# New call orders in the first three groups and a rearranged end of a decoder-layer kernel

**Trace summary.** The page is one execution under the profiler, slowest core; times in us unless marked ns, Lnnn a source line. Parts: engine busy times, 40 slices in busy tenths (PEclk is TensorE's granted clock), DMA queues, the critical chain, the costliest instruction groups (busy, mean ns, idle before and its releaser), DMA issues.

```text
span 400.6 us, 6583 instructions; the slowest of 8 cores (397.7 to 400.6 us)
## 1 busy us (share of the span) xinstructions
PE 385.3 (96%) x2367; PEld 296.9 (74%) x2367; DVE 351.8 (88%) x545; ACT 335.1 (84%) x444; POOL 51.6 (13%) x70
## 2 busy tenths in 40 slices
PE   4988999989999999999999999999999999999996
PEld 4846787668777867778777877787777877777665
DVE  3569799879999999999999999999999999997374
ACT  1268999989999889999799879987999899976435
POOL 2023111110210112011111111011201400112000
PEclk9999999999999999999999999999999999999999
DMA  7999999999999999999999699998999899599301
GB/s 185 297 330 342 331 344 341 310 347 337 340 337 346 341 346 332 330 344 321 322 337 349 246 300 329 352 354 262 311 337 355 268 307 347 229 236 331 130 2 46
DMA packets 18324, 119.69 MB, mean 299 GB/s; under 512 B 2838, under 2 KB 3489, under 8 KB 4215
## 3 DMA queue, kind: packets, MB, share of 16 engines
q1 hardware_dynamic: 16994, 118.05, 88.2%
q0 software_dynamic: 864, 1.07, 1.3%
q10 hardware_dynamic: 434, 0.15, 0.2%
HBM read 118.62 MB, written 0.63 MB: 298 GB/s over the span
## 4 chain that ended last, share of the span: by engine, by line
PE 61%; DMA 16%; ACT 8%; DVE 6%; issue 6%; SPq 1%; DVEq 0%; ACTq 0%
PE proj L424 27%; DMA raw<-in_w 16%; PE acc L501 14%; PE t_pre L523 4%; PE y_ps L603 3%; ACT w_hi L919 2%; PE proj L501 2%; PE t_pre L405 1%; DVE w_lo L1294 1%; PE seg_ps L589 1%; PE proj L814 1%; PE acc L878 1%; PE t_mix L578 1%; ACT L982 1%; SPq L303 1%
## 5 line engine op out<-in xcount | busy, mean ns | idle before, releaser
L1294 DVE TENSOR_TENSOR w_lo<-raw,w_hi 128x2048 fp32r<-128x2048 f32 x48 | 108.3, 2289 | 0.7 <-ACT w_hi L921 0.5
L921 ACT CAST w_hi<-raw 128x2048 fp32r<-128x2048 f32 x48 | 91.3, 1912 | 3.4 <-DMA raw<-in_w 3.4
L1284 DVE SCALAR_TENSOR_TENSOR w_lo<-raw,gnw,w_hi 128x1024 fp32r<-128x1024 f32 x64 | 79.1, 1293 | 1.1 <-ACT w_hi L912 1.1
L424 PE MATMUL proj<-w_hi,h_hi 128*112 128x512 f32 x192 | 79.6, 415 | 0.0
L424 PE MATMUL proj<-w_lo,h_hi 128*112 128x512 f32 x192 | 75.7, 394 | 0.0
L424 PE MATMUL proj<-w_hi,h_lo 128*112 128x512 f32 x192 | 75.4, 393 | 0.0
L912 ACT ACTIVATE w_hi<-raw,gnw 128x1024 fp32r<-128x1024 f32 x64 | 70.1, 1149 | 2.0 <-DMA raw<-in_w 2.0
L1379 DVE SCALAR_TENSOR_TENSOR conv<-t_pre,par,conv 128x111 f32<-128x111 f32 (+2 forms) x240 | 59.6, 325 | 6.3 <-ACT conv L959 6.2
L501 PE MATMUL acc<-w_hi,y_hi 128*112 128x512 f32 x112 | 45.7, 408 | 0.9 <-DVE y_lo L1412 0.9
L383 POOL TENSOR_TENSOR skip<-hid,rows 112x512 f32<-112x512 f32 x16 | 21.4, 1340 | 188.4 <-ACT hid L973 188.4
L501 PE MATMUL acc<-w_lo,y_hi 128*112 128x512 f32 x112 | 44.1, 394 | 0.0
(11 more groups left out here) (225 smaller groups left out, 592.1 us busy)
## 6 DMA issues: line engine op xcount, KB each, us to landing
raw<-in_w SPq DMA_DIRECT2D x108, 1024.0 KB, 17.0
raw<-in_ctx_t SPq DMA_DIRECT2D x1, 1504.0 KB, 16.7
raw<-in_ctx_n SPq DMA_DIRECT2D x1, 1500.0 KB
raw<-in_w SPq DMA_DIRECT2D x1, 512.0 KB, 12.2
decay<-in_x SPq DMA_DIRECT2D x2, 224.0 KB, 4.3
hid<-in_ffn_bias POOLq DMA_DIRECT2D x1, 448.0 KB, 10.1
out_x<-base SPq DMA_DIRECT2D x1, 224.0 KB, 2.4
out_x<-base SPq DMA_DIRECT2D x2, 112.0 KB, 1.9
```

Source lines behind the costliest of these rows:

```text
L424: mm = pe.matmul(dst, l[:, k, :], w(u)[:, cols(j)], start=first and j == 0 and n == 0, stop=last and j == len(k_tiles) - 1 and n == 2)
L921: nc.scalar.copy(hi_of(u)[:], raw_slot(u)).then_inc(hi_done, 1)
L1284: a = stt(lo_of(u)[:, c], raw_slot(u)[:, c], gnw[:, t:t + 1], hi_of(u)[:, c].bitcast(F32), ALU.mult, ALU.subtract)
L1294: tt(lo_of(u)[:], raw_slot(u), hi_of(u)[:].bitcast(F32), ALU.subtract).then_inc(lo_done, 1)
```

**Old kernel.**

| | before |
|---|---|
| median of 3 runs | 402.87 us (402.78 to 403.26) |
| the profiled execution: its own time | 402.4 us |
| the profiled execution: span of the slowest core | 400.6 us |
| TensorE (PE) matmuls busy | 385.3 us, 96% |
| VectorE (DVE) busy | 351.8 us, 88% |
| ScalarE (ACT) busy | 335.1 us, 84% |
| GpSimd (POOL) busy | 51.6 us, 13% |
| DMA, mean over the span | 299 GB/s |
| granted TensorE clock, mean of each core | 0.996 to 1.000 |

**Reference program.**

```python
# x: 112 x 1024, ctx: 375 x 1024 for one core
def mamba(x, norm_w, in_proj_w, conv_w, conv_b, dt_bias, A_log, Dp, gnorm_w, out_proj_w):
    h = x * rsqrt(mean(x * x) + EPS) * norm_w
    gate, hBC, dt = split(h @ in_proj_w.T)             # 8192, 8192 + 2 * 1024, 128
    hid, B, C = split(silu(causal_conv(hBC, conv_w, conv_b)))
    dt = softplus(dt + dt_bias)
    A = -exp(A_log) * dt
    M = (C @ B.T per group) * exp(segsum(A))           # one chunk: S = 112 < 128
    y = M @ (hid * dt) + Dp * hid
    yg = y * silu(gate)
    y = yg * rsqrt(mean(yg * yg per group) + EPS) * gnorm_w
    return x + y @ out_proj_w.T

def attention(q, ctx):
    return softmax(q @ ctx.T) @ ctx

def ffn(x, weight, bias, gate_w, in_scale, out_scale):
    r = softmax(x @ gate_w.T)
    return (x * (r @ in_scale)) @ sign(weight).T * (r @ out_scale) + bias

x = x + mamba(layernorm(x), ...)
x = x + attention(layernorm(x), ctx)
x = x + ffn(layernorm(x), ...)
```

**Patch.**

- On all engines the lists of calls of groups 0, 1 and 2 are in a new order; the calls themselves are the same, and groups 3 to 7 keep theirs.
- The attention's second product is formed in three parts too. ScalarE, which already copied the context rows once to sum them, now writes their high part in that copy; GpSimd takes the low part in three subtractions of 125 x 1024; VectorE takes the low part of the turned probabilities. A quarter then has nine matmuls in place of three.
- The feed-forward units are loaded, signed and multiplied in the order 0, 2, 1, 3: the first 512 output columns are finished before the others begin, and the others are finished 256 columns at a time. ScalarE takes the signs of units 0 and 2 ahead of the exponential of the softmax, and of 1 and 3 behind the copy of the probabilities.
- The three transposes of the context sums stand ahead of the turning of x1 on TensorE, and one small scaling on VectorE moves ahead of the scaling of the feed-forward input.

```diff
--- before.py
+++ after.py
@@ -53,6 +53,7 @@
 QUARTER = HALF // 2
 PIECES = [(0, 2), (2, 4), (4, 6), (6, 8)]
 ROWS = 32
+FFN_ORDER = [0, 2, 1, 3]
 STORES = [(0, HALF), (HALF, HALF + QUARTER), (HALF + QUARTER, D)]
 SPARE_HI = 2
 WARM_START, WARM_H = 6, 3
@@ -278,11 +280,14 @@
 
         stream_t, centred = conv[:, 0:KD, :], h_all[:]
         ctx_sum, minus_mean_1, ctx_sum_rows = sb("ctx_sum", [P, CK])[0:LC, :], small[:, 49:50], acc[1][0:S, 0:LK]
-        unread = w_hi[place[N_MIX] % RING_HI][0:LC, 0:D]
+        def ctx_part(ring, c):
+
+            return ring[(len(split_units) + c // 2) % len(ring)][0:LC, c % 2 * D:(c % 2 + 1) * D]
+
+        prob_hi, prob_lo = y_hi[0:LC, 0:CK, :], y_lo[0:LC, 0:CK, :]
         gate_sum, minus_mean, logits = small[:, 40:40 + NE], small[:, 48:49], small[:, 32:32 + NE]
         diag_mean, mean_row = y[:, 0:S], acc[0][:, P:P + S]
         prob = gate[:, 0:LK]
-        prob_t = gate_rows[0:LC, HALF:HALF + CK * S].rearrange("p (c i) -> p c i", c=CK)
         tall_route, bias, out_scale = gate_rows[:, HALF + CK * S:HALF + (CK + 1) * S], hid, skip
         wide_exp = y[:, 2 * P:3 * P]
 
@@ -310,9 +315,9 @@
                 sp.dma_start(tall_scales[0][ROWS * n:ROWS * n + NE, lo * P:hi * P], scales_d[:, lo * P:hi * P]).then_inc(scales_in, 16)
             for h in range(2):
                 sp.dma_start(half(tall_scales[1], h)[ROWS * h:ROWS * h + NE, :], half(scales_d[:, D:], h)).then_inc(scales_in, 16)
-            for f in range(N_FFN):
-                sp.wait_ge(lo_done, splits(N_MIX - RAW + 4 + f))
-                sp.dma_start(ffn_slot(f), w_d[N_MIX + f]).then_inc(w_in[(c0 + 4 + f) % RAW], 16)
+            for n, f in enumerate(FFN_ORDER):
+                sp.wait_ge(lo_done, splits(N_MIX - RAW + 4 + n))
+                sp.dma_start(ffn_slot(n), w_d[N_MIX + f]).then_inc(w_in[(c0 + 4 + n) % RAW], 16)
             for n, (lo, hi) in enumerate(STORES):
                 sp.wait_ge(f_done, n + 1)
                 sp.dma_start(out[:, lo:hi], base[:, lo:hi]).then_inc(stored, 16)
@@ -391,6 +396,11 @@
 
             pool.wait_ge(y_added, 2 * G)
             pool.dma_start(bias[:], bias_d).then_inc(bias_in, 16)
+            for c in range(CK):
+                pool.wait_ge(ctx_summed, c + 1)
+                pool.wait_ge(unit_done, N_MIX - RING_LO + 1 + c // 2)
+                nc.gpsimd.tensor_tensor(ctx_part(w_lo, c), ctx_rows[:, c, :], ctx_part(w_hi, c).bitcast(F32), ALU.subtract)\
+                    .then_inc(ctx_low, 1)
             for n, col, count in ((2, 2, 4), (3, 4, 10)):
                 pool.wait_ge(tail_ln, count)
                 nc.gpsimd.tensor_scalar(small[:, 5:6], small[:, 1:2], EPS, None, ALU.add).then_inc(eps_added, 1)
@@ -477,6 +487,14 @@
                 pe.wait_ge(x1_done, 3 + n)
                 lo, hi = LAST_PARTS[n]
                 turn(x1_banks[n], lambda t: base[:, lo + t * P:lo + (t + 1) * P], (hi - lo) // P, S, S).then_inc(x1_turned, 1)
+
+            def turn_sums():
+
+                pe.wait_ge(ctx_summed, CK)
+                pe.wait_ge(x1_done, 2)
+                for c in range(CK):
+                    mm = pe.transpose(ctx_sum_rows[:, c * LC:(c + 1) * LC], ctx_sum[:, c:c + 1].broadcast_to([LC, S]), ident[0:LC, 0:LC])
+                mm.then_inc(sums_turned, 1)
 
             def project_out(u):
 
@@ -504,6 +522,7 @@
                     if last and n == 1:
                         mm.then_inc(x1_out, 1)
                     if last and n == 1 and part == 1:
+                        turn_sums()
                         turn_x1(0)
                 if not last:
                     mm.then_inc(unit_done, 1)
@@ -649,61 +668,61 @@
             slot(0, 3)
             slot(0, 4)
             slot(0, 5)
-            cb(0)
             turn_pre(0, 2)
             slot(0, 6)
-            back(0, 0)
             slot(0, 7)
             seg(0, 0)
             slot(0, 8)
+            cb(0)
             slot(1, 0)
-            back(0, 1)
             seg(0, 1)
             slot(1, 1)
+            seg(0, 2)
+            back(0, 0)
+            seg(0, 3)
             slot(1, 2)
+            back(0, 1)
             y_product(0, 0)
-            seg(0, 2)
             slot(1, 3)
-            seg(0, 3)
             slot(1, 4)
-            cb(1)
             y_product(0, 1)
             turn_pre(1, 1)
             slot(1, 5)
+            cb(1)
             slot(1, 6)
             slot(1, 7)
+            seg(1, 0)
             turn_y(0, 0)
-            seg(1, 0)
             slot(1, 8)
+            turn_y(0, 1)
             turn_pre(1, 2)
+            slot(1, 9)
+            slot(1, 10)
             back(1, 0)
...
@@ -801,11 +820,6 @@
                 pe.matmul(mean_row, ones[0:S, :], diag_mean, start=True, stop=True).then_inc(mean_mm, 1)
 
             turn_x1(1)
-            pe.wait_ge(ctx_summed, CK)
-            pe.wait_ge(x1_done, 2)
-            for c in range(CK):
-                mm = pe.transpose(ctx_sum_rows[:, c * LC:(c + 1) * LC], ctx_sum[:, c:c + 1].broadcast_to([LC, S]), ident[0:LC, 0:LC])
-            mm.then_inc(sums_turned, 1)
             pe.wait_ge(ctx_in, 16)
             for k in range(KD):
                 for n, (lo, hi) in enumerate(LAST_PARTS):
@@ -822,12 +836,16 @@
                 mm = pe.transpose(proj[1][0:LC, c * S:(c + 1) * S], prob[:, c * LC:(c + 1) * LC], ident[0:S, 0:S])
             mm.then_inc(pt_mm, 1)
             pe.wait_ge(pt_copied, 1)
-            pe.wait_ge(ctx_rows_in, 16)
+            pe.wait_ge(ctx_low, CK)
+
             def attend(q):
 
-                for c in range(CK):
-                    mm = pe.matmul(at_banks[q][0:S, 0:QUARTER], prob_t[:, c, :],
-                                   quarter(ctx_rows[:, c, :], q), start=(c == 0), stop=(c == CK - 1))
+                for n, (p, ring) in enumerate([(prob_hi, w_hi), (prob_hi, w_lo), (prob_lo, w_hi)]):
+                    if q == 0 and p is prob_lo:
+                        pe.wait_ge(pt_low, 1)
+                    for c in range(CK):
+                        mm = pe.matmul(at_banks[q][0:S, 0:QUARTER], p[:, c, :], quarter(ctx_part(ring, c), q),
+                                       start=(n == 0 and c == 0), stop=(n == 2 and c == CK - 1))
                 mm.then_inc(at_mm, 1)
 
             def route_logits(copies, lo, hi):
@@ -881,24 +899,30 @@
                 if last:
                     mm.then_inc(f_mm, 1)
 
-            for f in range(N_FFN):
+            def ffn_unit(f, n):
+
+                lo, hi = STORES[n]
                 pe.wait_ge(hi_done, place[N_MIX + f] + 1)
-                if f == 1:
+                ffn_products(f, f_banks[n], slice(lo % HALF, lo % HALF + hi - lo), f >= 2)
+
+            ffn_unit(0, 0)
+            ffn_unit(2, 0)
+            for n in range(1, len(STORES)):
+                if f_banks[n] is t_mix:
                     pe.wait_ge(xs_done, len(PIECES))
-                for b, (lo, hi) in enumerate(STORES):
-                    if lo // HALF == f % 2:
-                        ffn_products(f, f_banks[b], slice(lo % HALF, lo % HALF + hi - lo), f >= 2)
+                ffn_unit(1, n)
+                ffn_unit(3, n)
 
         @block.scalar
         def _(act):
             def split_hi(u):
 
                 if u >= N_MIX:
-                    act.wait_ge(w_in[(c0 + 4 + u - N_MIX) % RAW], in_count(u))
+                    act.wait_ge(w_in[(c0 + 4 + FFN_ORDER.index(u - N_MIX)) % RAW], in_count(u))
                 else:
                     act.wait_ge(w_in[u % RAW], 16 * (u // RAW + 1))
                 if u >= N_MIX:
-                    after = u + SPARE_HI - RING_HI
+                    after = N_MIX + FFN_ORDER.index(u - N_MIX) + SPARE_HI - RING_HI
                     if after == N_MIX - 1:
                         act.wait_ge(x1_out, len(LAST_PARTS))
                     else:
@@ -1038,10 +1062,10 @@
             def sum_ctx(c):
 
                 act.wait_ge(ctx_rows_in, 16)
-                act.wait_ge(unit_done, N_MIX - RING_HI + 1)
+                act.wait_ge(unit_done, N_MIX - RING_HI + c // 2)
                 if c:
                     act.wait_ge(ctx_summed, c)
-                nc.scalar.activation(unread, ctx_rows[:, c, :], ACT.Copy, accum_out=ctx_sum[:, c:c + 1]).then_inc(ctx_summed, 1)
+                nc.scalar.activation(ctx_part(w_hi, c), ctx_rows[:, c, :], ACT.Copy, accum_out=ctx_sum[:, c:c + 1]).then_inc(ctx_summed, 1)
 
             def copy_x1(n):
 
@@ -1064,85 +1088,85 @@
             split_hi(4)
             evict(0, 1)
             split_hi(5)
+            tap0(0, 1)
             slot(0, 0)
-            tap0(0, 1)
+            silu(0, 0)
+            silu(0, 1)
             slot(0, 1)
-            silu(0, 0)
             evict(0, 2)
             slot(0, 2)
-            silu(0, 1)
             tap0(0, 2)
-            hid_evict(0, 0)
+            slot(0, 3)
             gate_silu(0, 0)
-            slot(0, 3)
+            silu(0, 2)
             decay_exp(0, 0)
             gate_silu(0, 1)
             slot(0, 5)
```

(150 more changed lines are left out.)

**Outcome.** About level: a run takes 0.29% less time than it did.

| | before | after |
|---|---|---|
| median time | 403.03 us (21 runs) | 401.74 us (21 runs) |
| ratio to before | | 0.9971, 95% interval 0.9960 to 0.9981 |
| profiled execution: its own time | 402.4 us | 402.14 us |
| profiled execution: span of the slowest core | 400.6 us (core 0) | 400.3 us (core 7) |

The kernel is faster by 0.29%, about 1.2 us.

The account below looks back on a forecast made before the run. The weight stream was taken to bound groups 0 to 2, and a single chain, mostly TensorE, the end. The sum was 402.87 - 1.3 (end) - 0.4 (groups) + 0.3 (GpSimd, VectorE) = 401.5 us, range 399.6 to 403.2 us.

Parts of the forecast that it names:

- The end is a chain in which savings count in full: End of the kernel: a single chain, mostly TensorE with short steps of other engines; three savings there, together 1.3 us.
- Attention: Attention at the end: a quarter takes 1.29 us now, nine split matmuls 1.07 us; four quarters save 0.9 us.
- Feed-forward order: Feed-forward layer at the end: same TensorE work, VectorE finishes the first half before the last matmul ends; about 0.3 us gained.
- Context sums: End of the kernel: taking the context sums out of the chain gains 0.1 us.
- Groups 0 to 2: Groups 0 to 2: new call orders can only fill small gaps in the weight stream; 0.4 us gained, either sign possible.
- GpSimd: End of the kernel: three subtractions take about 8.7 us, ending near the softmax scale's need, and VectorE slows; 0.3 us lost.
- The slower kernel: End: GpSimd's subtractions delay additions into x1, softmax scale about 2 us late; 403.9 us; chance of slower by over 0.2% 0.17.

**Why the prediction was right, and which of its terms were not.**

**The main cause.** The kernel became faster by 0.29% (401.74 against 403.03 us) because its end became about 1.44 us shorter on every core that is not held up: from the first addition into x1 (the input plus the mixer's output) to the last addition of the kernel 31.46 us before, 30.02 us after. Most of that is the attention's second product, 0.90 us on the core that was followed step by step. The new end with the old orders of groups 0 to 2 had a mean span 1.46 us below the kernel before, over cores at a granted clock of 0.99 or more on one chip; the new orders with the old end lay 0.05 us below it, within the noise of about 0.2 us of each mean. The 95% interval of the gain in time, 0.19% to 0.40% or 0.8 to 1.6 us, holds the 1.44 us. That the gain is the end's is shown by these two opposite runs; how it divides among the changes of the end is read from one core's chain of waits, and no run took them one by one.

**The end is a chain in which savings count in full: right.** The prediction put 1.3 us on the end, as the sum of three savings, and 1.42 us were gained on core 3, the core whose chain was compared stretch by stretch: 0.90 us in the attention, 0.29 us before the softmax and 0.23 us behind the feed-forward products. The stretches between them, 2.79 and 5.68 us, did not change at all.

**Attention: right, 0.9 us forecast, 0.90 us measured.** The forecast priced a quarter of the attention, with nine split matmuls in place of three of plain float32. The price came from a neighbour of the same shape: eight split matmuls of 256 columns took 0.95 us, so nine should take 1.07 us, and took 1.06 us, against 1.29 us for three of plain float32. The Trainium skill says in "FP8 and Floating Point Precision", section "TensorE Precision Notes", that a true float32 product takes four passes through the array. If a split matmul is counted as one pass, twelve passes became nine, a quarter less as an estimate from that page. The trace agrees roughly: a quarter became 18% shorter, as each plain float32 product stands in it as two matmul records of 0.215 us in the chain, 0.43 us or 3.6 times the 0.118 us of one split product.

**Feed-forward order: right, 0.3 us forecast, 0.23 us measured.** The forecast was that VectorE would be done with the first half of the columns before the last matmul ends. TensorE's work stayed the same, 7.7 to 7.8 us from the first product to the end of the last. Before, VectorE's six passes stood one behind the other from 394.01 to 397.01 us and ended 1.2 us behind the last matmul; after, only two short ones follow it and end 0.9 us behind it.

**Context sums: too low, 0.1 us forecast, 0.29 us measured.** The forecast took the three transposes of the context sums out of the chain at 0.1 us, without a working. They take 0.32 us. In their new place they fall into the time in which TensorE waited for the addition into x1 anyway: the output products behind that turning began 1.41 us after the start of the addition both before and after the change, while in their old place the transposes were fully on the path.

**Groups 0 to 2: wrong, 0.4 us forecast, none found.** The prediction said that the weight stream bounds these groups and that new orders could only fill small gaps in it, called the sign open, and still booked a gain. Between 40 and 60 us the stream ran at 339 GB/s before and at 340 GB/s with the new orders alone, at a DMA share of 1.00 or more both times, and from 40 to 160 us at 338 to 340 and 337 to 339 GB/s on the eight cores. The loads already followed each other without a gap that an order of calls could fill; the consistent term would have been zero. With the new end in place the new orders gained nothing either: a mean span of 398.24 us with them and 398.17 us without.

**GpSimd: wrong, 0.3 us of loss forecast, none found.** The forecast had GpSimd's three subtractions of the context's low part end only 0.65 us before the softmax scale, which GpSimd computes next, is wanted, and VectorE slowed beside them; for both it booked 0.3 us. It took 8.7 us for the three. Their start was right, 0.7 us ahead of the first addition into x1, but they took 7.03 us, so the softmax scale was ready 1.15 us before it was wanted. The 8.7 us came from one GpSimd operation of 112x512 that took 1.45 us; the same operation took 1.05 us in the median of its 16 times on that core, and 1.45 to 3.21 us only the four times when a VectorE instruction with two inputs in SBUF ran beside it for long. The slowdown of VectorE beside GpSimd did not come either: the two additions into x1 took 1.64 us before and 1.64 us with a subtraction running beside them. The price of 1470 against 622 ns had been read from a multiply with both inputs in SBUF, whereas these additions read one input from PSUM. The Trainium skill, "SBUF — State Buffer", section "Who interferes with whom", states just this: a VectorE instruction with two SBUF inputs contends with a GpSimd instruction that reads SBUF, one with a single SBUF input outside the two-port modes does not. Both measurements here agree with it. The price was carried over from an instruction of another kind.

The slower kernel that the prediction named, in which GpSimd holds up the additions into x1 and delivers the scale 2 us late, did not come about for the same reasons.

The terms for groups 0 to 2 and for GpSimd, a gain of 0.4 us and a loss of 0.3 us, cancelled to 0.1 us, and so the total came out right with two of its steps wrong. That part of it is luck.

**A cost that the prediction did not see.** ScalarE now takes the signs of two feed-forward units ahead of the softmax exponential, and the second waits for a load. In one profiled execution the load landed late on four of eight cores, and the exponential started 1.35 to 2.69 us behind the maximum instead of 0.84 us. On the slowest core the end then took 31.84 us, more than before the change. In a second profiled execution of the same kernel, and in two of the new end with the old orders, no core was late. With that sign moved behind the exponential none was, on 16 cores, but the mean span fell only from 398.24 to 398.15 us, within the noise. So it explains why the first profile of the kernel after shows 400.3 us against 400.6 us, hardly a gain, and no steady loss on the mean of the cores is seen. How often it happens, and what it costs the slowest core and so the time, stays open.

**What to carry to other kernels.**

Read the gain of a change in a serial end from a fixed event near its start to the end, core by core: here that stretch repeated within 0.03 us before and within 0.08 us with the new end, while whole spans differ by some 3 us between cores. Book nothing for reordering in a stretch where the weight stream has no gap. Do not put an instruction that waits for a load ahead of one on the critical path in the same in-order engine unless the load is sure to be there; and price contention, the slowing of one engine by another, only from an instruction whose operands lie in the same memories.

**What the runs showed of the hardware.**

- The time from issue to landing of a 1 MB load differed a good deal between cores doing the same work at the same stage: the median of the four feed-forward loads was 12.0 us on core 3 and 16.1 us on core 7 of one execution. The four cores with the late exponential had 14.9 to 16.1 us, the four others 12.0 to 14.1 us.
- GpSimd's subtraction of 125x1024 with both inputs in SBUF took 2.34 us each (7.03 us for three). The Trainium skill, "GPSIMD Engine Reference", section "Elementwise — side-by-side cycle accounting", gives 4497 ns for an addition of 2048 elements, of which half is 2.25 us, as an estimate for 1024 elements; the trace agrees within 4%.
- On core 0 of the kernel before, the slowing of VectorE and GpSimd beside each other fell on either engine. A VectorE multiply of 112x448 with both inputs in SBUF took 1.47 us in place of 0.62 us where a GpSimd operation had begun 0.47 us before it; where VectorE's subtraction of 128x2048 kept its 2.29 us, the GpSimd operation that began beside it took 3.21 us in place of 1.05 us.
- Six cores had a granted clock of 0.92 to 0.93 on the mean of the span and yet an end of 29.99 to 30.05 us with the new end, the same as at full clock: their clock was 1.00 from 200 us on. On two others at a mean of 0.93 it was 0.81 near the end (382 to 398 us), and the old end took 34.96 and 35.01 us there. So a clock that is low on the mean of the span need not be low at the end.
